# Experts and combining in one stage, outputs moved between partitions by GpSimd, two extra matmuls per expert group

### Which function is being tuned?

```
logits = einsum('bsd,ed->bse', x, gate_w) + gate_b
probs = softmax(logits, axis=1)
vals, idx = top_k(probs.transpose(0, 2, 1), 8)
topv = vals.transpose(0, 2, 1)
flat_idx = idx.transpose(0, 2, 1).reshape(Bn, 8 * E)
gathered = take_along_axis(x, flat_idx[:, :, None], axis=1).reshape(Bn, 8, E, Dn)
pooled = einsum('bked,bke->bed', gathered, topv)
h = concatenate([pooled.transpose(1, 0, 2), ones], axis=-1)
h = gelu(einsum('ebd,edh->ebh', h, weight1), approximate=False)
h = concatenate([h, ones], axis=-1)
out = einsum('ebh,eho->ebo', h, weight2).transpose(1, 0, 2)
weighted = einsum('beo,bke->bkeo', out, topv).reshape(Bn, 8 * E, O)
outputs = zeros((Bn, Sn, O)).at[arange(Bn)[:, None], flat_idx].add(weighted)
```

### Which lines change?

The two stages become one block. Each of them now keeps expert outputs on the chip: GpSimd issues eight transfers per group, from the 128 rows in `oe` to one partition per expert and batch parity in `oe_all`, and waits for a group's transfers before it issues the next. Biases are loaded once and enter by one matmul before each set of four experts' matmuls, with a selection matrix (`pick`) that GpSimd makes. The weights `w1` of group 0 are loaded during `route`; five tiles of routing weights are loaded behind the last expert weights. After each group TensorE multiplies the identity with 512 columns of `x_sb` twice, into PSUM banks that are written again before they are read. The output bank of the second matmuls is one instead of two, the banks of combining four instead of eight.

The removed bodies of `experts` and `combine` are the ones shown above.

```diff
@@ -33,6 +33,7 @@
 NBLK = L // T
 E, H, TOPK = 64, 512, 8
 KE = H // 128
+GE = 4
 Q = 128
 NQ = L // Q
 WINDOW, STRIDE, FIRST = 128, 64, 4
@@ -1205,7 +1206,7 @@
                                           ).then_inc(keys_ready, 1)
 
 
-def route(nc, d, x_sb, pooled):
+def route(nc, d, x_sb, pooled, weights):
 
     NP = B // 2
     GONE = -3.0e38
@@ -1283,6 +1284,8 @@
                 for dst, name in ((ident, "c_ident"), (mean_w, "c_mean"), (gate_w, "L1_ffn_gate_w"),
                                   (gate_b, "L1_ffn_gate_b")):
                     sp.dma_start(dst[:], d[name]).then_inc(loaded, 16)
+                w1, w1_loaded = weights
+                load_w1(sp, d, w1, w1_loaded, 0)
 
 
             def pe_t1(pe, b):
@@ -1530,217 +1533,214 @@
                 pool.wait_ge(wn_saved, 16 * NP)
 
 
...
+def expert_weights(nc, st):
+    w1 = [st.sb("w1_0", [C, GE, H])]
+    w1_loaded = [st.sem(f"w1_loaded{i}") for i in range(2)]
+    return w1, w1_loaded
+def load_w1(eng, d, w1, w1_loaded, g):
+    eng.dma_start(w1[g % 2][:], d["w1"][g * GE:(g + 1) * GE, 0:C, :].rearrange("e c h -> c e h")
+                  ).then_inc(w1_loaded[g % 2], 16)
+def load_w2(eng, d, w2, w2_loaded, g):
+    eng.dma_start(w2[g % 2][:], d["w2"][g * GE:(g + 1) * GE, 0:H, :].rearrange("e (q j) o -> q e (j o)", j=KE)
+                  ).then_inc(w2_loaded[g % 2], 16)
+def experts_and_combine(nc, d, x_sb, pooled, weights, out):
+    NGRP = E // GE
+    NP = B // 2
+    NWN = 5
+    w1, w1_loaded = weights
+    with ExitStack() as ctx:
+        st = Store(nc, ctx)
+        w1 = w1 + [st.sb("w1_1", [C, GE, H])]
+        w2 = [st.sb(f"w2_{i}", [128, GE, KE, C]) for i in range(2)]
+        w2_loaded = [st.sem(f"w2_loaded{i}") for i in range(2)]
+        ident = st.sb("ident_e", [128, 128])
+        pick = [st.sb(f"pick{i}", [E, GE, B]) for i in range(4)]
+        b1 = st.sb("b1", [E, H])
+        b2 = st.sb("b2", [E, C])
+        he = st.sb("he", [128, H])
+        he_t = st.sb("he_t", [128, KE, 128])
+        oe = [st.sb(f"oe{i}", [128, C]) for i in range(2)]
+        oe_all = st.sb("oe_all", [2 * E, NP, C])
+        wn = [st.sb(f"wn_c{i}", [2 * E, L]) for i in range(NWN)]
+        ps_h = [st.ps(f"ps_eh{i}", [128, H]) for i in range(2)]
+        ps_t = st.ps("ps_et", [128, KE, 128])
+        ps_o = st.ps("ps_eo", [128, 512])
+        ps_c = [st.ps(f"ps_c{i}", [128, 512]) for i in range(4)]
...
+        MOVES = 2 * GE * 16
+        with nc.Block() as block:
+            def load_wn(eng, j):
+                eng.dma_start(wn[j % NWN][:], d["s_wn"][j]).then_inc(wn_loaded[j % NWN], 16)
+            @block.sync
+            def _(sp):
+                load_w2(sp, d, w2, w2_loaded, 0)
+                load_w1(sp, d, w1, w1_loaded, 1)
+                load_w2(sp, d, w2, w2_loaded, 1)
+                for g in range(2, NGRP):
+                    sp.wait_ge(h_done, g - 1)
+                    load_w1(sp, d, w1, w1_loaded, g)
+                    sp.wait_ge(o_done, g - 1)
+                    load_w2(sp, d, w2, w2_loaded, g)
+                for j in range(NWN):
+                    load_wn(sp, j)
+                for b in range(B):
+                    sp.wait_ge(added, b * 2 + 2)
+                    sp.dma_start(out[b], x_sb[:, b, :]).then_inc(stored, 16)
+                sp.wait_ge(stored, 16 * B)
+            def pe_first(pe, g):
+                pe.wait_ge(w1_loaded[g % 2], 16 * (g // 2) + 16)
+                pe.wait_ge(pick_ready, g + 1)
+                if g >= 2:
+                    pe.wait_ge(he_ready, g - 1)
+                bank = ps_h[g % 2]
+                nc.tensor.matmul(bank[:], pick[g % 4][:].rearrange("e a b -> e (a b)"), b1[:], start=True, stop=False,
+                                 skip_group_check=True)
+                for c in range(GE):
+                    last = nc.tensor.matmul(bank[32 * c:32 * c + 32, :], pooled[:, g * GE + c, :], w1[g % 2][:, c, :],
+                                            start=False, stop=True, skip_group_check=True)
+                last.then_inc(h_done, 1)
+            def pe_turn(pe, g):
+                pe.wait_ge(he_ready, g + 1)
+                if g:
+                    pe.wait_ge(het_ready, g)
+                for j in range(KE):
+                    last = nc.tensor.transpose(ps_t[:, j, :], he[:].rearrange("q (a j) -> q j a", j=KE)[:, j, :],
+                                               ident[:])
+                last.then_inc(t_done, 1)
+            def pe_second(pe, g):
+                pe.wait_ge(w2_loaded[g % 2], 16 * (g // 2) + 16)
+                if g:
+                    pe.wait_ge(oe_ready, g)
+                nc.tensor.matmul(ps_o[:, 0:C], pick[g % 4][:].rearrange("e a b -> e (a b)"), b2[:], start=True, stop=False,
+                                 skip_group_check=True)
+                pe.wait_ge(het_ready, g + 1)
+                for j in range(KE):
+                    for c in range(GE):
+                        last = nc.tensor.matmul(ps_o[32 * c:32 * c + 32, 0:C], he_t[:, j, 32 * c:32 * c + 32],
+                                                w2[g % 2][:, c, j, :], start=False, stop=(j == KE - 1),
+                                                skip_group_check=True)
+                last.then_inc(o_done, 1)
+            def pe_idle(pe):
+                for n in range(2):
+                    nc.tensor.matmul(ps_c[n][:], ident[:], x_sb[:, 0, 0:512])
+            @block.tensor
+            def _(pe):
+                pe.wait_ge(loaded, 48)
+                pe_first(pe, 0)
+                for g in range(NGRP):
+                    pe_turn(pe, g)
+                    if g + 1 < NGRP:
+                        pe_first(pe, g + 1)
+                    pe_second(pe, g)
+                    pe_idle(pe)
+                pe.wait_ge(oe_moved, MOVES * NGRP)
+                for j in range(NP):
+                    pe.wait_ge(wn_loaded[j % NWN], 16 * (j // NWN) + 16)
+                    for q in range(2):
+                        for h in range(2):
+                            n = 4 * j + 2 * q + h
+                            if j:
+                                pe.wait_ge(added, n - 3)
+                            nc.tensor.matmul(ps_c[n % 4][:], oe_all[E * q:E * q + E, j, :],
+                                             wn[j % NWN][E * q:E * q + E, h * 512:(h + 1) * 512]).then_inc(mm_done, 1)
+            def pool_move(pool, g):
+                pool.wait_ge(oe_ready, g + 1)
+                if g:
+                    pool.wait_ge(oe_moved, MOVES * g)
+                for c in range(GE):
+                    for q in range(2):
+                        e = g * GE + c
+                        pool.dma_start(oe_all[E * q + e:E * q + e + 1, :, :],
+                                       oe[g % 2][32 * c + q:32 * c + 32:2, :]).then_inc(oe_moved, 16)
+            @block.gpsimd
+            def _(pool):
+                pool.wait_ge(loaded, 48)
+                for g in range(-2, NGRP):
+                    if g + 2 < NGRP:
+                        if g >= 2:
+                            pool.wait_ge(o_done, g - 1)
+                        apart(pool, waits_apart)
+                        nc.gpsimd.tensor_copy(pick[(g + 2) % 4][:], ident[0:E, (g + 2) * GE:(g + 3) * GE].unsqueeze(2)
+                                              .to_broadcast([E, GE, B])).then_inc(pick_ready, 1)
+                    if g >= 0:
+                        pool_move(pool, g)
+            def act_gelu(act, g):
+                act.wait_ge(h_done, g + 1)
+                if g:
+                    act.wait_ge(t_done, g)
+                nc.scalar.activation(he[:], ps_h[g % 2][:], ACT.Gelu).then_inc(he_ready, 1)
+            @block.scalar
+            def _(act):
+                act.dma_start(ident[:], d["c_ident"]).then_inc(loaded, 16)
+                act.dma_start(b1[:], d["w1"][:, C, :]).then_inc(loaded, 16)
+                act.dma_start(b2[:], d["w2"][:, H, :]).then_inc(loaded, 16)
+                act_gelu(act, 0)
+                for g in range(NGRP):
+                    if g + 1 < NGRP:
+                        act_gelu(act, g + 1)
+                for j in range(NWN, NP):
+                    act.wait_ge(mm_done, 4 * (j - NWN) + 4)
+                    load_wn(act, j)
+            def dve_turned(dve, g):
+                dve.wait_ge(t_done, g + 1)
+                if g:
+                    dve.wait_ge(o_done, g)
+                nc.vector.tensor_copy(he_t[:], ps_t[:]).then_inc(het_ready, 1)
+            def dve_oe(dve, g):
+                dve.wait_ge(o_done, g + 1)
+                if g >= 2:
+                    dve.wait_ge(oe_moved, MOVES * (g - 1))
+                nc.vector.tensor_copy(oe[g % 2][:], ps_o[:, 0:C]).then_inc(oe_ready, 1)
+            @block.vector
+            def _(dve):
+                for g in range(NGRP):
+                    dve_turned(dve, g)
+                    dve_oe(dve, g)
+                for n in range(4 * NP):
+                    dve.wait_ge(mm_done, n + 1)
```

(73 more changed lines are left out.)

### Where does the old version spend its time?

The page is one execution under the profiler, slowest core; times in us unless marked ns, Lnnn a source line. Parts: engine busy times, 40 slices in busy tenths (PEclk is TensorE's granted clock), DMA queues, the critical chain, the costliest instruction groups (busy, mean ns, idle before and its releaser), DMA issues. The chain is left out here.

```text
span 2999.4 us, 152876 instructions
## 1 busy us (share of the span) xinstructions
PE 2771.2 (92%) x64479; PEld 2496.3 (83%) x64479; DVE 1768.4 (59%) x10035; ACT 2021.6 (67%) x6682; POOL 719.2 (24%) x1225
## 2 busy tenths in 40 slices
PE   0699999999999999999999999995999999888785
PEld 0599999999999999999999999994888888788331
DVE  6555555555555555555555555555777778787114
ACT  4477777777777777777777777773878888454000
POOL 0122222222222222222222222221122221232000
PEclk9999999999999999999999999997999999999558
DMA  6000000000000000000000000001111110011768
GB/s 252 3 5 4 5 5 5 5 5 5 5 5 5 5 5 5 5 5 5 5 5 4 5 5 5 5 5 44 36 37 36 36 36 15 31 42 45 272 223 322
DMA packets 64110, 116.06 MB, mean 39 GB/s; under 512 B 24480, under 2 KB 30176, under 8 KB 63296
## 3 DMA queue, kind: packets, MB, share of 16 engines
q1 hardware_dynamic: 50800, 86.80, 8.2%
q10 hardware_dynamic: 10320, 11.09, 1.2%
q0 software_dynamic: 2304, 8.39, 0.7%
HBM read 79.51 MB, written 26.35 MB: 35 GB/s over the span
## 5 line engine op out<-in xcount | busy, mean ns | idle before, releaser
L574 DVE CUSTOM_DVE_ANT_1 h_parts<-ps_ta,h_parts 128x64 f16<-128x64 f32 x1024 | 230.1, 225 | 660.8 <-ACT ps_ta L494 660.0
L492 ACT ACTIVATE h_parts<-ps_ha,z_undo 128x64 f16<-128x64 f32 x1024 | 318.2, 311 | 318.6 <-PE ps_ha L414 282.0
L414 PE MATMUL ps_ha<-h_parts,w_hi 128*128 128x32 f16 x8192 | 519.6, 177 | 0.1
L414 PE MATMUL ps_ha<-h_parts,w_lo 128*128 128x32 f16 x8192 | 514.8, 176 | 0.0
L414 PE MATMUL ps_hb<-h_parts,w_lo 128*128 128x32 f16 x8192 | 514.8, 176 | 0.0
L414 PE MATMUL ps_hb<-h_parts,w_hi 128*128 128x32 f16 x8192 | 514.5, 176 | 0.0
L414 PEld LDWEIGHTS ps_ha<-h_parts,w_hi 128*128 128x128 f16 x8192 | 395.1, 96 | 62.4 <-issue 52.3
L414 PE MATMUL ps_ha<-h_parts,w_hi_s 128*128 128x32 f16 x8192 | 368.9, 176 | 0.5 <-DVE none L574 0.5
L414 PE MATMUL ps_hb<-h_parts,w_hi_s 128*128 128x32 f16 x8192 | 359.6, 176 | 0.0
L414 PEld LDWEIGHTS ps_hb<-h_parts,w_hi 128*128 128x128 f16 x8192 | 349.9, 96 | 0.0
L414 PEld LDWEIGHTS ps_ha<-h_parts,w_lo 128*128 128x128 f16 x8192 | 349.7, 96 | 0.0
(11 more groups left out here) (278 smaller groups left out, 7827.4 us busy)
## 6 DMA issues: line engine op xcount, KB each, us to landing
w<-in_w SPq DMA_DIRECT2D x32, 1024.0 KB
x_sb<-in_x SPq DMA_DIRECT2D x8, 2048.0 KB, 22.9
r_b<-s_ln SPq DMA_DIRECT2D x32, 512.0 KB, 3.7
out_y<-x_sb SPq DMA_DIRECT2D x32, 512.0 KB, 6.5
s_wn<-wn POOLq DMA_DIRECT2D x16, 512.0 KB, 3.0
wn_c<-s_wn ACTq DMA_DIRECT2D x16, 512.0 KB, 6.0
sm<-rows SPq DMA_DIRECT2D x384, 1.0 KB, 2.0
w_stage<-in_L_conv_w_hh SPq DMA_DIRECT2D x1, 1024.0 KB, 5.7
```

The source lines that it names most:

```text
L414: ins = nc.tensor.matmul(ps_h[half][i][:, p, m % 2, s // 2, :], w[:, k, m * 128:(m + 1) * 128], hx[q][:, k, r, :], start=False, stop=last, ...
L492: nc.scalar.activation(h_hi[p][:, 2 * half:2 * half + 2, s, :], z, ACT.Tanh, scale=z_undo[:, 0:1]).then_inc(hi_ready[half], 1)
L574: nc.vector.tensor_tensor_reduce(h_lo[p][:, 2 * half:2 * half + 2, s, :], h[half][:], h_hi[p][:, 2 * half:2 * half + 2, s, :], H_SCALE, -3 ...
```

### What were the times without the change?

| what | value |
| --- | --- |
| median time | 2998.76 us |
| profiled execution, its own time | 3001.53 us |
| its span in the profile | 2999.4 us |
| busy share of the span: PE, PEld, DVE, ACT, POOL | 92%, 83%, 59%, 67%, 24% |
| first matmul of the experts, at | 2787.74 us |
| last copy of expert outputs, at | 2908.98 us |
| first matmul of combining, at | 2916.17 us |
| granted clock of TensorE, 2880 to 2900 us | 0.50 |
| PEld of combining waiting for outputs from DRAM | 56.3 us, 16 times |

### Faster or slower?

Change in run time: +0.23%.

The changed kernel takes 3005.66 us (median of 6 runs, 3004.47 to 3008.80) against 2998.91 us of the kernel before beside it (median of 6): a ratio of 1.0023, with a 95% interval of 1.0012 to 1.0034. It is slower, by 0.23%. The span of its profiled execution is 3002.9 us, the execution's own time 3004.76 us.

What follows compares the result with a forecast made beforehand. It took GpSimd's transfers to pace the expert stage (about 9 us more) and DMA engines to bound combining; with gains of about 18 us, 9 minus 18 gave nine less, a few more if combining moves faster: 2985 us, range 2955 to 3022.

Steps and rivals of the forecast that it cites:

- waits for the last one, which landed 3.0 us after its issue here: Expert stage: GpSimd adds this landing wait to 4.8 us of issuing eight transfers, about 7.8 us a group.
- If their activity brings the full clock: Expert stage: with two added idle matmuls a group, TensorE's group falls to about 6 us, idle matmuls included.
- GpSimd sets the pace: Expert stage: GpSimd's issuing and waiting take about 7.8 us a group against 7.25, about 9 us more over 16 groups.
- some 3 us earlier: Start of experts: weights of group 0 come during routing, so the first matmul, at 2787.74 before, starts about 3 us earlier.
- 15 us less: Combining: 22.5 MB in place of 26.2 at 331 GB/s, 68 us against 83 before.
- The strongest way to end slower: Expert stage: TensorE stays at half clock, about 10.5 us a group, 52 us more, about 3033 us; slower overall had 0.28.

### Why was the prediction right or wrong?

The main cause of the slower kernel is one wait on GpSimd: it stands still until a group's eight small transfers have landed before it issues the next group's, and beside the weight loads the last of them landed 5.5 us after its issue, in the mean of 13 groups. With that wait alone taken away the kernel took 2971.64 us, 0.990 of the kernel before, instead of 3005.66, 1.0023 of it. The forecast was a faster kernel, 2985 us.

- **The step that failed: "waits for the last one, which landed 3.0 us after its issue here".** The 3.0 us came from transfers in routing, where the DMA engines had little to do (31 to 45 GB/s in the slices of the profile's page). In the expert stage, with 217 to 283 GB/s of traffic, the median landing was 5.2 us, and 1.65 us once the weight loads had ended. The cycle, from one group's first transfer to the next group's, was forecast as 4.8 us of issuing plus the 3.0, 7.8 us. It was 9.4 us, although eight issues took only 3.83 us. Against 7.25 us of before that is 28 us over 13 loaded cycles, not the forecast's 9 over 16. (The 7.25 is one group; all 15 intervals of before, from 2792.25 to 2904.44, have a mean of 7.48, which leaves 25 us.) A kernel that loaded the weights of two groups only, and kept the wait and the idle matmuls, had a landing of 1.7 us and a cycle of 6.1 us. The profile before held the right number: its own stores of expert outputs, 16 KB each in the same stage, landed in 4.8 us (the last column, the median of 64).

```profile
s_oe<-oe ACTq DMA_DIRECT2D x64, 16.0 KB, 4.8
```

- **The fit of the Trainium skill.** The Trainium skill, "DMA: Bandwidth & Descriptors", section "Anatomy of one DMA — SWDGE (gpsimd) path", fits one GpSimd transfer as 2.0 us plus its bytes at 436 GB/s, so about 2.0 us for these 8 KB by an estimate from that page. The trace has 1.6 us at the least and 5.1 at the median: the fit is near only where no large loads run beside the transfer. The same page of the Trainium skill, section "Queues, rings and completion order", says that a DMA engine serves its queues in turn, a packet at a time, so a small transfer shares the engines with the loads; the runs agree with that in effect, 1.7 us without loads and 5.1 with them.
- **"If their activity brings the full clock": right in part.** In windows of 40 us from 2800 to 2920 the granted clock was 0.83 to 0.87, against 0.50 to 0.59 before. The idle matmuls cost 1.98 us a group at full clock, and where nothing stopped TensorE its group fell from 7.25 us to 5.9 (2814.58 to 2820.44). But the changed kernel without them still had 0.73 to 0.76 in these windows, so part of the gain comes from something else in the change, which no run isolates. While GpSimd's wait set the pace the idle matmuls bought nothing: without them the changed kernel took 2999.81 us, about 6 us less. With the wait gone they are worth 15.1 us: 2971.64 with them at a clock of 1.00, 2986.76 without at 0.71 (2840 to 2880 us).
- **Behind the wait stands the next limit.** With the wait gone the cycle was 7.03 us, not TensorE's 5.9: a weight load can start only when the matmuls have freed its buffer, and five loads of 9.0 to 10.3 us stood on the chain that ended last from 2816 to 2888 us.
- **"GpSimd sets the pace": right in kind.** The chain that ended last ran through its issues and landings. What was wrong was the size: the landing was priced without the weight loads that run beside it.
- **The first matmul "some 3 us earlier": wrong.** It came 1.9 us later, at 2789.61, because the bias tiles that it now needs landed 6.8 us after their issue, beside three weight loads.
- **Left out: the tail.** From the last copy of outputs (2929.78) to combining (2940.78) were 11.0 us, two groups' transfers in turn; before, that stretch took 7.2 us.
- **Combining "15 us less": too small, the gain was 21.1.** It was reckoned at the 331 GB/s of before as if the DMA engines were its limit. They were not: from 2916 us on their rate fell to between 55 and 131 GB/s four times (slices of 2.1 us), and the chain that ended last spent 51.9 of the 83.2 us on reads of expert outputs, 64 KB each, which were issued only when the matmuls ahead had freed a buffer. With five tiles loaded ahead they ran at 417 GB/s, and 83.2 us became 62.1; with two tiles ahead it was 74.9.
- **The strongest way to end slower, TensorE at half clock,** did not happen: the granted clock from 2880 to 2900 us was 0.91. The kernel ended slower for another reason.

In sum, combining and the expert stage moved by -21.1 and +22.7 us where -15 and +9 were forecast, the first matmul by +1.9 where -3 was, and the kernel by +3.5 in its span (+6.75 between the medians).

### What carries over to other kernels?

Take the landing time of a small transfer from the stage in which it will run, beside the traffic that it will meet there, and ask what stands still until it lands. Guard each buffer by a semaphore of its own, waited for only where the buffer is written again: the same landing time, 5.4 us, then held up no engine from 2805 to 2900 us, and the weight loads became the limit. And judge work that only keeps the clock up after the wait that sets the pace is gone: the same idle matmuls went with 6 us lost before and 15 us won after.

### What did the runs show of the hardware?

- Eight transfers of 8 KB from GpSimd cost 3.8 us of issue in every run (4.0 for the first eight), some 0.49 us each; their landing moved between 1.6 and 7.3 us, with medians of 5.1 us in the changed kernel and 1.7 us where the weight loads were left out.
- In the changed kernel TensorE was busy 9.28 of 10 us from 2790 to 2800 us, and its clock was 0.50 (1.2 GHz). The first two weight loads of the idle matmuls began at 2801.74; the next came 0.58 us later, and from there on they came every 0.43 us, as in the groups after it, with the clock at 0.95 from 2800 to 2820 us. The timeline of TensorE's weight loads:

```profile
2801.74 0.34 PEld L1655 LDWEIGHTS ps_c<-x_sb,ident_e 128*128 128x128 f32 x2 [0.38 <-issue]
...
2802.32 0.19 PEld L1655 LDWEIGHTS ps_c<-x_sb,ident_e 128*128 128x128 f32 x1 [0.24 <-issue]
...
2802.75 0.19 PEld L1655 LDWEIGHTS ps_c<-x_sb,ident_e 128*128 128x128 f32 x1 [0.24 <-issue]
```

- This first rise is not owed to the idle matmuls: it came at nearly the same place without them. In the changed kernel without idle matmuls the 32 matmuls of a group's second set took 1.93 us at 2800.95 and 1.08 us at 2806.16 (the rows below, from the timeline of TensorE); in the kernel before they took 1.94 us at 2797.03 and 1.08 us at 2803.58.

```profile
2800.95 1.93 PE L1647 MATMUL ps_eo<-w,he_t 128*32 128x128 f32 x32
...
2806.16 1.08 PE L1647 MATMUL ps_eo<-w,he_t 128*32 128x128 f32 x32
```

- What the idle matmuls did was to hold the clock up: with GpSimd's wait gone it was 1.00 with them and 0.71 without, from 2840 to 2880 us. In the kernel before it was 0.67 from 2800 to 2820 us, and 0.50 from 2880 to 2900 us with TensorE busy 19.93 of 20 us.
